# Group norm statistics taken with the columns on partitions, and the token norm's root moved late on ScalarE

**Profiler page.** How to read it: one execution, slowest core, us unless ns; L and a number is a source line. 1 busy time by engine, 2 the same in 40 slices (tenths; PEclk the granted TensorE clock), 3 DMA queues, 4 the chain that set the end, 5 groups by cost and what they waited for, 6 DMA issues and landing times.

```text
span 937.4 us, 19440 instructions
## 1 busy us (share of the span) xinstructions
PE 773.9 (83%) x7328; PEld 542.4 (58%) x7328; DVE 548.7 (59%) x1008; ACT 462.7 (49%) x890; POOL 79.8 (9%) x64
## 2 busy tenths in 40 slices
PE   5959989787878865999889799896787787768994
PEld 4827785445664543388777488653555554534883
DVE  5963455575657799525610624657457478955454
ACT  4823535425541777444368334562545238853541
POOL 0000000000100000004620000000011000000165
PEclk9979999879999989999979899997999899879997
DMA  8766000003870000013468800000078200000044
GB/s 235 237 259 247 1 1 2 1 0 59 169 136 0 14 1 1 2 45 134 165 231 301 352 1 2 2 1 0 1 141 168 54 1 3 1 1 1 1 172 188
DMA packets 41583, 78.09 MB, mean 83 GB/s; under 512 B 1424, under 2 KB 34448, under 8 KB 35088
## 3 DMA queue, kind: packets, MB, share of 16 engines
q1 hardware_dynamic: 39184, 60.03, 17.8%
q0 software_dynamic: 2304, 16.78, 9.6%
HBM read 56.61 MB, written 20.19 MB: 82 GB/s over the span
## 4 chain that ended last, share of the span: by engine, by line
PE 53%; issue 24%; DVE 14%; ACT 4%; POOL 3%; DMA 1%; POOLq 0%; DVEq 0%; SPq 0%; ACTq 0%
PE bank_v L706 4%; PE bank_a L444 3%; PE bank_v L631 3%; PE bank_v L466 3%; PE bank_a L466 3%; PE bank_a L489 3%; POOL big L1178 3%; PE bank_v L897 3%; PE bank_a L457 2%; PE bank_v L731 2%; PE bank_a L522 2%; DVE big L1610 2%; DVE bn L1507 2%; ACT big L1090 2%; PE bank_a L750 2%
## 5 line engine op out<-in xcount | busy, mean ns | idle before, releaser
L1178 POOL TENSOR_TENSOR big<-big 128x512 f32<-128x512 f32 x44 | 63.1, 1460 | 347.5 <-DVE big L1676 347.5
L818 PE MATMUL bank_a<-cst,big 128*128 128x128 f32 x256 | 43.0, 305 | 27.5 <-DVE big L1610 25.4
L1676 DVE TENSOR_TENSOR big<-bank_a,big 128x512 f32<-128x512 f32 x64 | 40.9, 684 | 40.5 <-PE bank_a L929 40.5
L1090 ACT ACTIVATE big<-bank_a,gs 128x512 f32<-128x512 f32 x64 | 38.7, 688 | 43.8 <-PE bank_a L457 43.8
L1171 POOL DMA_DIRECT2D big<-x x16 | 16.4, 1028 | 505.4 <-DVE big L1575 505.4
L1579 DVE COPY h1w<-bank_v 128x512 f32<-128x512 f32 x64 | 43.7, 688 | 25.5 <-PE bank_v L731 25.4
L1056 ACT ACTIVATE za<-big 128x512 f32<-128x512 f32 x64 | 40.3, 630 | 35.1 <-DVE big L1491 17.0
L818 PEld LDWEIGHTS bank_a<-cst,big 128*128 128x128 f32 x256 | 31.0, 154 | 40.8 <-issue 20.5
L897 PEld LDWEIGHTS bank_v<-wgs,big 128*128 128x128 f32 x384 | 47.0, 204 | 9.1 <-issue 9.1
L1159 ACT ACTIVATE big<-bank_v 128x512 f32<-128x512 f32 x48 | 28.7, 597 | 44.7 <-PE bank_v L897 44.7
L897 PE MATMUL bank_v<-wgs,big 128*128 128x128 f32 x384 | 49.3, 290 | 0.0
(11 more groups left out here) (396 smaller groups left out, 1806.2 us busy)
## 6 DMA issues: line engine op xcount, KB each, us to landing
big<-x SPq DMA_DIRECT2D x16, 1024.0 KB, 16.9
big<-x POOLq DMA_DIRECT2D x16, 1024.0 KB, 8.1
out<-big SPq DMA_DIRECT2D x16, 1024.0 KB, 4.0
za<-x SPq DMA_DIRECT2D x16, 512.0 KB, 3.8
zb<-x SPq DMA_DIRECT2D x16, 512.0 KB, 4.5
head_tables<-big SPq DMA_DIRECT2D x1, 3328.0 KB, 28.9
big<-head_tables SPq DMA_DIRECT2D x1, 3328.0 KB, 12.0
col<-cols SPq DMA_DIRECT2D x1, 933.0 KB, 4.9
```

Of the source, the lines that this page charges most:

```text
L818: last = tr(A(n)[:, N * j:N * j + N], big2[:, at:at + N], ident)
L1090: nc.scalar.activation(dst, src, func, bias=gs[:, turn:turn + 1] if kind == "tile" else 0.0)\
L1178: tt(dst, dst, tile_rows(big1, g), ALU.add).then_inc(out_pool.sem, 1)
L1676: tt(tile_rows(big1, k), A(n)[:, :].rearrange("p (e n) -> p e n", e=2), tile_rows(big1, k), ALU.mult)\
```

**Starting point.**

| | us |
|---|---|
| median of 3 runs | 937.12 |
| the profiled execution: its own time | 939.1 |
| the profiled execution: its span | 937.4 |
| PE busy | 773.9 (83%) |
| DVE busy | 548.7 (59%) |
| ACT busy | 462.7 (49%) |
| mean granted clock of TensorE | 0.926 of full speed |
| first pass, from the copy of the square sums to the first matmul of `st2` (54.5 to 63.9): PE busy, granted clock | 3.29, 0.53 |
| first pass, 73.4 to 83.0 (transposes, start of the Gram matrix): PE busy, granted clock | 8.61, 1.00 |

**Computes.**

```python
def _gn(v, G=32, eps=1e-5):
    B_, H_, W_, C_ = v.shape
    g = v.reshape(B_, H_, W_, G, C_ // G)
    m = jnp.mean(g, axis=(1, 2, 4), keepdims=True)
    s = jnp.var(g, axis=(1, 2, 4), keepdims=True)
    return ((g - m) / jnp.sqrt(s + eps)).reshape(v.shape)

def instance_norm(x, w=None, b=None):            # over the last two axes
    mu = jnp.mean(x, axis=(-2, -1), keepdims=True)
    var = jnp.var(x, axis=(-2, -1), keepdims=True)
    y = (x - mu) * jax.lax.rsqrt(var + EPS)
    ...

x = x + _L0_conv_ref(_gn(x), ...)     # tokens = _gn(x) as (b*C, 1, H, W); tok_n = instance_norm(tokens)
                                      # xf = rfft2(tok_n); k, q, v from its low modes; attention; two mixing layers
x = x + _L1_conv_ref(_gn(x), ...)     # gated triangle product
return x
```

**Modification.** The column sums of `yw` and of the squares are taken as columns, with the image column on the partition: `s2w` is a matmul of the square sums against one column of ones, a reduction gives the other sum, and one matmul against the constant `quad` adds each group of four channels (`group`). One root and one reciprocal of a single column follow. The rows of mean and inverse deviation, which the token norm needs, are made by a matmul of ones with two scaled identities (`rows_gn`) after the first unit of `st2`. The token norm's root is taken by ScalarE before the eviction of the eighth unit of `st2` instead of before the first; `sbc` moves behind the transposes on TensorE and behind the four evictions on VectorE; `std` becomes a reciprocal of the row of inverse deviations instead of a copy.

```diff
@@ -129,7 +129,7 @@
 AU = Units([("st1", 32), ("st2", 8), ("xft", 4), ("xct", 2), ("rh", 4), ("wh", 4), ("pta", 1), ("whb", 2), ("ptb", 1), ("whc", 2), ("inv0", 8), ("y", 16),
             ("inv1", 8), ("p1", 48), ("zh", 4), ("inv2", 8), ("p2", 16),
             ("x2t", 32), ("abx", 8), ("af", 4), ("lead", LEAD), ("znt", 4), ("zz", 32)])
-VU = Units([("s2", 1), ("s12t", 1), ("sum", 1), ("sbc", 1), ("xft", 4), ("gram", 1), ("rh", 4), ("sc", 2), ("wh", 8), ("u", 2), ("bsum", 1), ("fy", 4), ("inv0", 8), ("mean", 1), ("y", 16),
+VU = Units([("s2", 1), ("s2w", 1), ("s1t", 1), ("group", 2), ("s2t", 1), ("rows_gn", 1), ("xft", 4), ("sbc", 1), ("gram", 1), ("rh", 4), ("sc", 2), ("wh", 8), ("u", 2), ("bsum", 1), ("fy", 4), ("inv0", 8), ("mean", 1), ("y", 16),
             ("rows", 2), ("o0", 2), ("var0", 1), ("inv1", 8), ("h1t", 32), ("zh", 4), ("hc", 2), ("hm", 4), ("o1", 2), ("var1", 1),
             ("inv2", 8), ("p2", 16), ("gn2", 1), ("bias", 2), ("ab", 16), ("zmean", 1), ("z", 4), ("zvar", 3), ("gate", TILES - LEAD)])
 
@@ -225,7 +225,7 @@
 
 
 
-DVE_STEPS = 65
+DVE_STEPS = 59
 
 
 def build(nc, x, const, places, cols, vec, proj, kernels_dram, out):
@@ -495,24 +495,32 @@
 
 
 
-                n = VU("s12t")
+                n = VU("s2w")
+                pe.wait_ge(vec_done.sem, vec_done.emptied(b, VU("s2")))
+                for i in range(4):
+                    last = mm(V(n)[:, 0:1], s2s[:, N * i:N * i + N], ones[:, 0:1], start=i == 0, stop=i == 3)
+                last.then_inc(vec_full.sem, 1)
+                n = VU("s1t")
                 pe.wait_ge(act_done.sem, act_done.emptied(b, AU("st1", 31)))
-                pe.wait_ge(vec_done.sem, vec_done.free(b, n))
-                tr(V(n)[:, 0:N], yw[:, 0, :], ident)
-                pe.wait_ge(vec_done.sem, vec_done.emptied(b, VU("s2")))
+                tr(V(n)[:, 0:N], yw[:, 0, :], ident).then_inc(vec_full.sem, 1)
+                n = VU("group", 1)
+                pe.wait_ge(vec_done.sem, vec_done.emptied(b, VU("s2w")))
+                mm(V(n)[:, 0:2], K("quad"), gs[:, 0:2], start=True, stop=True).then_inc(vec_full.sem, 2)
+                n = VU("s2t")
                 pe.wait_ge(place_in.sem, place_in.at(b, 16))
                 for i in range(4):
-                    last = mm(V(n)[:, N:2 * N], place[:, N * i:N * i + N], s2s[:, N * i:N * i + N], start=i == 0, stop=i == 3)
+                    last = mm(V(n)[:, 0:N], place[:, N * i:N * i + N], s2s[:, N * i:N * i + N], start=i == 0, stop=i == 3)
                 last.then_inc(vec_full.sem, 1)
-
-                n = VU("sum")
-                pe.wait_ge(vec_done.sem, vec_done.emptied(b, VU("s12t")))
-                mm(V(n)[:, 0:2 * N], ones, s12[:, :], start=True, stop=True).then_inc(vec_full.sem, 1)
 
 
 
                 pe.wait_ge(fw_ready.sem, fw_ready.at(b, 1))
                 for u in range(8):
+                    if u == 1:
+                        n = VU("rows_gn")
+                        pe.wait_ge(gn_ready.sem, gn_ready.at(b, 1))
+                        pe.wait_ge(vec_done.sem, vec_done.free(b, n))
+                        mm(V(n)[:, 0:2 * N], ones, diag[:, :], start=True, stop=True).then_inc(vec_full.sem, 1)
                     n = AU("st2", u)
                     pe.wait_ge(act_done.sem, act_done.free(b, n))
                     for j in range(2):
@@ -527,12 +535,6 @@
                     last.then_inc(act_full.sem, 1)
 
 
-                n = VU("sbc")
-                pe.wait_ge(diag_ready.sem, diag_ready.at(b, 1))
-                pe.wait_ge(vec_done.sem, vec_done.free(b, n))
-                mm(V(n)[:, 0:N], ones, diag[:, 0:N], start=True, stop=True).then_inc(vec_full.sem, 1)
-
-
                 for u in range(8):
                     pe.wait_ge(act_done.sem, act_done.emptied(b, AU("st2", u)))
                     n = VU("xft", u // 2) if u % 2 else AU("xft", u // 2)
@@ -553,6 +555,10 @@
                     if c == 31:
                         last.then_inc(vec_full.sem, 1)
 
+                n = VU("sbc")
+                pe.wait_ge(diag_ready.sem, diag_ready.at(b, 1))
+                pe.wait_ge(vec_done.sem, vec_done.free(b, n))
+                mm(V(n)[:, 0:N], ones, diag[:, 0:N], start=True, stop=True).then_inc(vec_full.sem, 1)
                 pe.wait_ge(xf_ready.sem, xf_ready.at(b, 1))
                 pe.wait_ge(vec_done.sem, vec_done.free(b, VU("gram")))
                 gram_of(range(16))
@@ -982,9 +988,13 @@
                             act.wait_ge(stored.sem, stored.at(b, 16))
                         nc.scalar.activation(yw[:, :, 4 * u:4 * u + 4].rearrange("p a t -> p t a"),
                              A(n)[:, :].rearrange("p (t a) -> p t a", t=4)[:, :, 0:65], ACT.Copy).then_inc(act_done.sem, 1)
-                square_root(32)
-                square_root(1)
+                roots[0] += 1
+                act.wait_ge(root_ask.sem, root_ask.at(b, roots[0]))
+                nc.scalar.activation(root[:, 0:1], root[:, 0:1], ACT.Sqrt, bias=sm[:, 63:64], scale=-1.0)\
+                    .then_inc(root_got.sem, 1)
                 for u in range(8):
+                    if u == 7:
+                        square_root(1)
                     act.wait_ge(act_full.sem, act_full.full(b, AU("st2", u)))
                     nc.scalar.activation(zb[:, TILE * u:TILE * u + TILE], A(AU("st2", u))[:, :], ACT.Copy).then_inc(act_done.sem, 1)
                 for u in range(4):
@@ -1343,33 +1353,35 @@
                 dve.wait_ge(vec_full.sem, vec_full.full(b, VU("s2")))
                 v.tensor_copy(s2s, V(VU("s2"))[:, :]).then_inc(vec_done.sem, 1)
                 s1, s2 = s12[:, 0:N], s12[:, N:2 * N]
-                n = VU("s12t")
+
+
+                dve.wait_ge(act_done.sem, act_done.emptied(b, AU("st1", 31)))
+                link(red(gs[:, 0:1], yw[:, 0, :], AX.X, ALU.add))
+                link(ts(gs[:, 0:1], gs[:, 0:1], N / L0, None, ALU.mult))
+                n = VU("s2w")
                 dve.wait_ge(vec_full.sem, vec_full.full(b, n))
-                ts(s1, V(n)[:, 0:N], N / L0, None, ALU.mult)
-                link_done(v.tensor_copy(s2, V(n)[:, N:2 * N]), n)
-
-                n = VU("sum")
+                v.tensor_copy(gs[:, 1:2], V(n)[:, 0:1]).then_inc(vec_done.sem, 1)
+                n = VU("s1t")
                 dve.wait_ge(vec_full.sem, vec_full.full(b, n))
-                link_done(red(gs[:, 0:64], V(n)[:, 0:256].rearrange("p (g q) -> p g q", q=4), AX.X, ALU.add), n)
-                link(ts(gs[:, 0:64], gs[:, 0:64], 1.0 / (4 * HW), None, ALU.mult))
-                link(tt(gs[:, 64:96], gs[:, 0:32], gs[:, 0:32], ALU.mult))
-                tt(root[:, 0:32], gs[:, 32:64], gs[:, 64:96], ALU.subtract).then_inc(root_ask.sem, 1)
+                ts(s1, V(n)[:, 0:N], N / L0, None, ALU.mult).then_inc(vec_done.sem, 1)
+                n = VU("group", 1)
+                dve.wait_ge(vec_full.sem, vec_full.full(b, n))
+                ts(sm[:, 10:11], V(n)[:, 0:1], 128.0 / 16 / HW, None, ALU.mult)
+                ts(gs[:, 2:4], V(n)[:, 0:2], 1.0 / HW, None, ALU.mult).then_inc(vec_done.sem, 2)
+                dve.wait_ge(vec_done.sem, vec_done.emptied(b, n))
+                stt(root[:, 0:1], gs[:, 2:3], gs[:, 2:3], gs[:, 3:4], ALU.mult, ALU.subtract).then_inc(root_ask.sem, 1)
+                ts(diag[:, 0:N], ident, gs[:, 2:3], None, ALU.mult)
+                link(ts(yw[:, 0, :], yw[:, 0, :], sm[:, 10:11], None, ALU.subtract))
+                inverse_root(sm[:, 11:12], 1)
+                ts(fws[:, :], K("fw"), sm[:, 11:12], None, ALU.mult).then_inc(fw_ready.sem, 1)
+                ts(diag[:, N:2 * N], ident, sm[:, 11:12], None, ALU.mult).then_inc(gn_ready.sem, 1)
+                n = VU("s2t")
+                dve.wait_ge(vec_full.sem, vec_full.full(b, n))
+                v.tensor_copy(s2, V(n)[:, 0:N]).then_inc(vec_done.sem, 1)
+                n = VU("rows_gn")
                 mean, rstd = mr_bc[:, 0:N], mr_bc[:, N:2 * N]
-                link(v.tensor_copy(mean.rearrange("p (g q) -> p g q", q=4), bc(gs[:, 0:32], 2, 4)))
-                inverse_root(gs[:, 64:96], 32)
-                v.tensor_copy(rstd.rearrange("p (g q) -> p g q", q=4), bc(gs[:, 64:96], 2, 4)).then_inc(gn_ready.sem, 1)
-                dve.wait_ge(gn_ready.sem, gn_ready.at(b, 1))
-
-                link(tt(tq[:, :], mean, ident, ALU.mult))
-                link(red(sm[:, 10:11], tq[:, :], AX.X, ALU.add))
-                link(tt(tu[:, :], rstd, ident, ALU.mult))
-                link(red(sm[:, 11:12], tu[:, :], AX.X, ALU.add))
-                link(ts(sm[:, 10:11], sm[:, 10:11], 128.0 / 16, None, ALU.mult))
-                link(ts(fws[:, :], K("fw"), sm[:, 11:12], None, ALU.mult))
-                dve.wait_ge(act_done.sem, act_done.emptied(b, AU("st1", 31)))
-                ts(yw[:, 0, :], yw[:, 0, :], sm[:, 10:11], None, ALU.subtract).then_inc(fw_ready.sem, 1)
-                v.tensor_copy(std[:, :].rearrange("p (g q) -> p g q", q=4), bc(root[:, 0:32], 2, 4))
-
```

(8 more changed lines are left out.)

**Estimate beforehand.** The prediction took the serial chain between square sums and second transform, where TensorE waits for VectorE, as the bound. Gains of 6.9 and 1.6 us less 2.0 lost gave 6.5 us, so 930.6 us, range 926.5 to 934.5.

**After the run.** Change in run time: -1.0%.

The changed kernel takes 928.8 us (median of 7 runs, 923.21 to 932.5) against 937.12 us before (7 runs, 935.47 to 942.24): 8.3 us less. The ratio, worked out from all runs and not from the two medians, is 0.9899 with a 95% interval of 0.9874 to 0.9924, so it is about 1% faster. The predicted range, 926.5 to 934.5 us, held the time. The profiled execution of the changed kernel took 928.15 us.

What follows compares the result with a forecast made beforehand.

Steps and rivals of the forecast that it cites:

- `st2` starts earlier: Between square sums and second transform: shorter serial chain takes 4.9 and 3.6 us, saving 3.5 and 3.4, 6.9 in all.
- clock inside `st2`: In st2: shorter, partly filled idle stretch keeps the clock higher; 1.6 of possible 2.4 us gained, second pass only.
- rows come into `st2`, `sbc` leaves: In and behind st2: the rows' matmul adds about 0.45 us, sbc leaving the path saves 0.42; these cancel.
- behind `st2`: After st2: late root and 0.9 us reciprocal delay VectorE 0.7 us, sbc's copy adds 0.3; 2.0 us lost in all.
- Its way to the other side: Behind st2: late root holds ScalarE's last eviction and VectorE's later work, 4 us a pass, no clock regained; 938.2 us.

**Why the prediction held, and where its terms were wrong.**

The main cause of the 8.3 us is that the second transform `st2` starts earlier. Counted from the copy of the square sums, it starts 4.6 us earlier in the first pass and 3.5 us in the second, 8.1 us in all; in a second trace of the changed kernel it is 7.3 us. Before, TensorE stood waiting there while VectorE worked through some fifteen short steps, most of them on rows of 32 to 256 values, and picked the two needed columns out of the rows. Now single columns go through a few steps, and the placing of the squares, 2.09 and 1.17 us that stood at the head of the chain, runs beside VectorE's last steps. With only the moves behind the statistics made on the old kernel, the time did not change (ratio 1.0001, 0.9989 to 1.0014).

The forecast, 930.6 us, was the sum of four terms. From two traces of the changed kernel against one of before, counted from the first matmul of `st2` and of the transposes, and with the matmul that makes the rows of mean and inverse deviation at 1.15 or 0.63 us and the one that spreads the token norm's scale (`sbc`) at 0.42 us (the clock is what is left of `st2`):

| term (us, both passes) | predicted | first trace | second trace |
|---|---|---|---|
| `st2` starts earlier | -6.9 | -8.12 | -7.30 |
| clock inside `st2` | -1.6 | -2.40 | -2.24 |
| rows come into `st2`, `sbc` leaves | 0 | +0.94 | +0.94 |
| behind `st2` | +2.0 | +0.51 | +0.53 |
| sum | -6.5 | -9.07 | -8.07 |

- The prediction costed the matmuls that add up the squares as a column (`s2w`) like the placing they resemble, at 2.09 and 1.17 us. They have one column instead of 128, and took 1.07 us in both passes of the first trace; in the first pass of the second trace they took 1.87. It also left the placing, which still stands ahead of `st2` on TensorE, out of its chain. In the first pass the placing is on the path: at a granted clock of 0.50 it takes 1.92 us, and `st2` starts 0.3 us after its table is ready, against 0.1 us in the second pass. The mechanism was right and the term too small.
- It let the rows that enter `st2` (0.45 us) and `sbc`, which leaves the path (0.42 us), cancel. The rows took 0.63 us at 2.4 GHz and 1.15 at 1.2 GHz: a loss of 0.9 us in all. This step failed: the rows enter `st2` near its start, where the clock can be low, while `sbc` left a place where it was high.
- It had VectorE come 0.7 us late to its evictions behind `st2` and the copy of `sbc` cost another 0.3 us a pass. The reciprocal of 128 columns took 0.95 us where 0.9 was estimated, and VectorE was 0.8 us late, but this step failed too. Its four evictions took 2.41 us back to back where TensorE fills a bank every 0.87 us, so VectorE had caught up by the last one. Only the copy of `sbc` remained, about 0.26 us a pass.
- It gave the clock 1.6 us, all in the second pass, out of a possible 2.4 that it had worked out from the first pass. In the second pass of the first trace `st2`, without the rows and `sbc`, fell from 9.1 to 7.4 us at a granted clock of 1.00. In the two traces it gave 2.4 and 2.2 us, spread otherwise: 0.7 and 1.7 us for the first and second pass in one trace, 1.6 and 0.6 in the other. Giving the first pass nothing was wrong. Some of this term may be scatter: with the old statistics and only the moves behind them, `st2` was 0.55 and 0.43 us shorter than before in one trace.
- Its way to the other side, that the late root would hold up ScalarE and VectorE, is refuted. With the root late, the stretch behind `st2` grew by only 0.26 us a pass. With the root taken early in the changed kernel the time was 934.23 us, 5.4 us more, and TensorE stood still for about 2 us a pass with its four banks full.

Three of these errors made the forecast gain too small, by 3.5 us together in the first trace and 2.5 in the second; the rows and `sbc` made it too large by 0.9 us. The forecast gain of 6.5 us was thus 2.6 and 1.6 us short of the two stretches and 1.8 us short of the measured time. That it came this close is in part luck.

How the wait and the clock share the cost was shown by making the wait longer again. With three unused operations on VectorE, which made the idle wait ahead of `st2` 1.8 and 2.1 us longer, the time was 939.2 us: 3.9 us of wait cost 10.4 us. With two unused matmuls of TensorE in that wait, the second pass's `st2` began 6.23 us after the copy of the square sums, as without them, but took 8.02 us at a granted clock of 1.00 instead of 10.48 at 0.75, and the time was 936.1 us. That is one trace of each kernel, but the medians of ten runs each lie 3.1 us apart the same way, and the intervals of their ratios to the kernel before do not overlap. So at that place an idle wait costs its own length and can also cost the clock, 2.5 us in that pass.

The Trainium skill, page "TensorE: Matmul & The Clock Gate", section "What's actually happening", says that "the default state is throttled, and activity releases the throttle". The pair of the last paragraph agrees: `st2` ran at 0.75 after an idle stretch of 2.8 us, and at 1.00 when matmuls filled part of it.

Two things stay open. The stretches explain 8.1 to 9.1 us, which agrees with the measured 8.3; but the rest of the span differs by up to 3.4 us between single traces of kernels that do the same work there (881.3 to 884.7 us). Of the 10.4 us that the idle wait cost, 2.5 to 3.5 us lie in that rest. Two traces of the changed kernel itself differ there too: 431.6 and 430.2 us between the two stretches, and 395.0 and 397.3 us behind the second, with TensorE busy for 323.5 and 326.3 us over the same 3,230 matmul records. So scatter of 1.4 and 2.3 us in these parts is shown; whether all of the difference is scatter or some follows from the change is not. The changed kernel's runs also spread more (923 to 932.5 us) than a few tenths of a per cent, and the granted clock goes with it: 0.943 in the fastest run, 0.931 in the slowest.

**What to carry to other kernels.**

Where TensorE waits for a small serial chain, do the statistics on the columns that release it, and put everything else that the chain used to produce behind the release, but check that no in-order engine then stands in front of that later part: here the root had to move along, or more than half of the gain was lost (5.4 of 8.3 us). Count an idle stretch of TensorE once for its length, and look whether the clock of the work behind it falls, which costs again. A follower that comes late costs little as long as it is faster than what feeds it and has caught up by the last item.

**What the runs showed of the hardware.**

- The same kernel, at the same place, can have TensorE at 2.4 GHz in one execution and at 1.2 GHz for part of `st2` in another. In the second trace TensorE was at work for 2.58 of the 4.15 us ahead of `st2` in the second pass, at a granted clock of 1.00, and `st2` then ran at a mean of 0.82. In the first trace these were 2.58 of 4.15 us, and `st2` ran at 1.00. In the kernel with the root taken early, which does the same up to there, they were 2.57 of 4.15 us at 1.00, and `st2` began at 0.50.
- VectorE's reciprocal took 0.16 us for one column, 0.35 for 32 and 0.95 for 128, about 6.2 ns a column more, where a copy of 128 columns took 0.22 to 0.29 us.
- Three scaled copies of 1,536, 1,536 and 512 columns in SBUF took 2.17 us together, 0.61 ns a column, against 0.69 us (1.35 ns a column) for the addition of two tensors of 512 columns in SBUF. At 128 columns a scaled copy and a two-input operation both took 0.28 to 0.29 us. The Trainium skill, page "VectorE: DVE Perf Modes", section "The perf-mode tier table (the rule you actually need)", gives float32 `tensor_scalar` in SBUF twice the rate of `tensor_tensor`; the trace agrees for the long operations.
